# A two-layer kernel: second attention's end and both norms behind it by token tile, the transposed inputs' two parts on VectorE, two experts chosen by counting

## The chip, the cores and the metric

The kernel runs on the 8 cores of one Trainium2 chip, one batch element per core, with no traffic between cores. The time is the device time of the slowest core in microseconds (us). Engines: TensorE (PE; its weight loads PEld), VectorE (DVE), ScalarE (ACT), GpSimd (POOL), and SyncE (SP), which issues DMAs.

## What is computed

Four blocks, each added to `x` (256 tokens of 128 features per core; a context of 512 tokens):

```python
x = x + _L0_xattn_ref(_layernorm(x, axis=-1), ctx_1024, ctx_1024, ...)   # 16 heads, learned temperature
x = x + _L0_ffn_ref(_layernorm(x, axis=-1), ...)                          # top-1 of 8 experts
x = x + _L1_xattn_ref(ctx_1024, _layernorm(x, axis=-1), mask_BxS2_bk1, ...)
x = x + _L1_ffn_ref(_layernorm(x, axis=-1), ...)
```

The change touches the end of the third block and the whole fourth. The third is an attention of 8 heads of 64 over 768 keys (512 of the context, 256 of the tokens); its output is projected and normed before it is added:

```python
out = jnp.einsum('bhij,bhjd->bhid', attn, v)
out = out.transpose(0, 2, 1, 3).reshape(b, m, INNER)
out = out @ Wo
return layernorm(out, ln_o_g, ln_o_b)
```

The fourth chooses two of 8 experts by softmax score plus a bias (the earlier expert wins a tie), weights them by their scores, and adds a shared expert:

```python
scores = jax.nn.softmax(logits.astype(jnp.float32), axis=-1)
_, sel = jax.lax.top_k(scores + expert_bias[None, :], K)
top_scores = jnp.take_along_axis(scores, sel, axis=-1)
```

Every expert is `silu(x @ w1) * (x @ w3) @ w2`. The kernel computes all eight and the shared one for all tokens and weights them by gates that are zero for the experts not chosen.

## The kernel before

One program per engine, written by hand; the order on an engine is the order of the code, and engines meet at semaphores alone. `Steps` counts VectorE's own instructions on one semaphore: `mark` counts one, `wait` waits for all marked ones, `wait(later=1)` for all but the last, `done` does both. An instruction that needs its predecessor's result waits that way even on the same engine.

Tokens are two tiles of 128 (`QT = 2`, index `q`). The heads of the second attention go in pairs `c` (0 to 3), and its work in 16 units `u` (head, token tile). `score(u)` makes the scores, `row_min` on VectorE their minimum, `exps` on ScalarE the weights, `transposes(u)` turns them for the next product, and both engines copy them out (`eT`). `values(c, part)` (L1470) multiplies a pair's turned weights by the values: 12 matmuls with 256 columns (both token tiles) and 64 outputs, the two heads of the pair on the two halves of the partitions. ScalarE's `output_copy(c)` (L1559) brings the result to SBUF. `project(c)` (L1493) multiplies it by `Wo`: four matmuls of 128 columns, one for each head and token tile. VectorE's `add_heads(c)` (L1667) scales each by the head's reciprocal sum and adds it to `y`: four updates of 128 x 128.

At the end: transposes of unit 15, `project(2)`, then `values(3, ...)` and `project(3)` for both token tiles at once. Then the output norm: `token_stats` on VectorE (L566, `bn_stats` for each tile and `bn_aggr` for each), `root` on ScalarE (L901), centring and gain, reciprocal (L907), and the sum into `X`. Then, in `experts1_vector`, the same for the norm ahead of the experts (statistics, root, reciprocal, `normed` L578). Each semaphore there is raised once, for both tiles.

Meanwhile TensorE runs `keep_busy(nc, t, 26, 3)` (L1750): 26 matmuls of 512 columns on zeros. Then it transposes both tiles of the normed tokens (L1753). The transposed input `XnT` is kept in two parts, high (rounded to fp32r) and low (what the rounding left): ScalarE casts the high part out of PSUM (L1799), VectorE subtracts it for the low part (L1819). The second attention's own input, the latents, is made the same way (ScalarE L1539, VectorE L1617). A product of two such inputs is three matmuls (`product`, L110): high by high, high by low, low by high.

Experts: `up(e)` is two products of 256 columns (six rows), `down(e)` two matmuls of 128 columns. TensorE runs `up(0)` with the router inside it, `up(1)` to `up(3)`, and then `down(e)` and `up(e+4)` in turn. Between them stand ScalarE's silu (L1808) and VectorE's `hidden(e)` (L1825), which multiplies the two halves; `down(e)` waits for it. VectorE's `add(e)` weights and adds.

The router on VectorE (L1846 on): softmax, bias, and then twice `first_of_max` (L1276): row maximum, equality with it, product with a rank that falls with the expert's number, maximum of that, and equality, which leaves the first of the largest. Each is an instruction that waits for the one before. `hidden(0)` and `hidden(1)` stand between:

```python
first_of_max(st, nc, t, t["k1"], t["L"])
hidden(0)
st.done(nc.vector.scalar_tensor_tensor(t["L"][:, :, :], t["k1"][:, :, :], -3e38, t["L"][:, :, :], ALU.mult, ALU.add))
first_of_max(st, nc, t, t["k2"], t["L"])
hidden(1)
```

Of the kernel before, what the change touches and what calls it, by code (L numbers as in the profile page):

```python
# [82 lines left out]
class Steps:  # L83
# [96 lines left out]
def tensors(nc, es):  # L180
# [40 lines left out]
    t["OT0"] = t["front"][:, 0:QUADS * SQ].rearrange("p (k q) -> p k q", k=QUADS)  # L221
    t["masked"] = t["front"][:, 0:NK1].rearrange("p (a k) -> p a k", a=2)
    t["OT"] = [t["front"][:, NK1 + i * SQ:NK1 + (i + 1) * SQ] for i in range(2)]
    for n in ("ksum", "qsum"):
# [58 lines left out]
    two("gwp", [P, E0], F32R)  # L283
    for n in ("L", "ex", "base", "key", "k1", "k2", "G"):
        sb(n, [P, QT, E0])
# [41 lines left out]
def semaphores(nc, es):  # L327
    names = """
    first_loaded keys_loaded queries_loaded quads_loaded values_loaded consts_loaded late_loaded wqkv_loaded mask_loaded
    up0a_loaded up0b_loaded down0a_loaded down0b_loaded up1_loaded wod_loaded  # L330
    dve_steps pool_steps v0_set zeros_set eps_set
    x_stats x_root x_scale xn_ready w1c_ready bo_added xt_mm xt_ready k0_mm k0_high k_mm k_ready q_mm q_high q_ready v_mm v_out bq_ready k_whole q_whole
    c_stats c_scales cn_ready ct_mm ct_out lv_ready
    s1_mm s1_min e1_ready e1_used max_mm max_out max_rows0 max_rows1 f_ready first_sums features m1_mm g1 m2_mm g2 m3_mm
    logt_limits logt_ready invt_ready t_ready s2_mm e2_half e2_ready pv_mm ot0_out ot0_mm on_ready on_mm on_out wo0_mm x1_ready
    v1_mm v1_out k1_mm k1_high k1_low masked_ready wqkv_split
    x1_stats x1_root x1_scale xn1_ready xt1_mm xt1_high xt1_low gw_split l0_mm shifted0 exps0 gates0 gt_mm gt_out bias_mm
    w1_split h_mm h_out y_mm y_added x2_ready
    kc_moved pair1_moved pairs_moved qlow_zeroed qlow_ready
    x2_stats x2_root x2_scale xn2_ready lat_mm lat_high lat_low job_mm job_act job_dve  # L340
    s_mm s_min e_ready et_mm et_dve et_act pv1_mm ot_out wo1_mm y_added1 y_stats y_root y_scale x3_ready
# [941 lines left out]


def router_weights(dve, st, nc, w, wp, done):
    st.done(nc.vector.tensor_copy(wp[0][:, :], w[:, :]))
    nc.vector.tensor_tensor(wp[1][:, :], w[:, :], wp[0][:, :].bitcast(F32), ALU.subtract).then_inc(done, 1)
# [76 lines left out]

def values1_bank(c):

    return 0 if c == IC - 1 else 6


def project_bank(c):  # L1370

    return 1 if c == IC - 1 else 6

# [9 lines left out]
def attention1_tensor(pe, nc, t, s):  # L1383
# [109 lines left out]
    def project(c):  # L1493
# [4 lines left out]
        for r in range(2):  # L1498
            for q in range(QT):
                mm = nc.tensor.matmul(ps[:, project_bank(c) + r, (QT + q) * P:(QT + q + 1) * P], t["OT"][c % 2][r * DH:(r + 1) * DH, q * P:(q + 1) * P],  # L1500
                                      t["wo"][r * DH:(r + 1) * DH, c, :], start=True, stop=True)
            mm.then_inc(s["wo1_mm"], 1)
    for n in range(EARLY):
        job(n)
# [3 lines left out]
    for u in range(UNITS):  # L1508
# [10 lines left out]
        if u >= 8 and u % 4 == 0:  # L1519
            project(u // 4 - 2)  # L1520

    project(IC - 2)
    for part in range(3):
        values(IC - 1, part)
    project(IC - 1)


def attention1_scalar(act, nc, t, s):
# [30 lines left out]
    def output_copy(c):  # L1559
        act.wait_ge(s["pv1_mm"], c + 1)  # L1560
        if c >= 2:
            act.wait_ge(s["wo1_mm"], 2 * (c - 1))
        nc.scalar.copy(t["OT"][c % 2], ps[:, values1_bank(c), 0:SQ]).then_inc(s["ot_out"], 1)

# [20 lines left out]
    load_table(nc, t, ACT.Sqrt, 8)  # L1585
    output_copy(IC - 1)
    root(act, nc, t, t["yr1"], t["ymv"][:, :, 1], s["y_stats"], s["y_root"])


def attention1_vector(dve, st, nc, t, s):  # L1590
# [123 lines left out]
    inverse_sums(IC - 1)  # L1714
    for c in range(IC - 2, IC):
        add_heads(c)

    st.wait()
    token_stats(dve, st, nc, t["y"], t["ystats"], t["ymv"], QT, s["y_stats"], last_ready=(s["y_added1"], IC))
    dve.wait_ge(s["y_stats"], 1)  # L1720
    for q in range(QT):
        st.mark(nc.vector.scalar_tensor_tensor(t["y"][:, q, :], t["y"][:, q, :], t["ymv"][:, q, 0:1], t["gout"], ALU.subtract, ALU.mult))
    st.wait()
    inverse_root(dve, nc, t["yrstd"], t["yr1"], s["y_root"], s["y_scale"])
    dve.wait_ge(s["y_scale"], 1)
# [68 lines left out]
def experts1_scalar(act, nc, t, s):  # L1794
    ps = t["ps"]
    root(act, nc, t, t["r1"], t["mv"][:, :, 1], s["x3_stats"], s["x3_root"])
    load_table(nc, t, ACT.Exp, 9)
    act.wait_ge(s["xt3_mm"], 1)
    nc.scalar.copy(t["XnTp"][0][:, :], ps[:, 7, 0:SQ]).then_inc(s["xt3_high"], 1)  # L1799

    act.wait_ge(s["shifted1"], 1)
# [9 lines left out]
def experts1_vector(dve, st, nc, t, s):  # L1811
    ps = t["ps"]
    st.wait()
    token_stats(dve, st, nc, t["X"], t["stats"], t["mv"], QT, s["x3_stats"], last_ready=(s["x3_ready"], 1))
    dve.wait_ge(s["x3_stats"], 1)
    inverse_root(dve, nc, t["rstd"], t["r1"], s["x3_root"], s["x3_scale"])
    normed(dve, nc, t, t["Xn"], t["X"], t["mv"], t["rstd"], QT, s["x3_scale"], s["xn3_ready"])
    dve.wait_ge(s["xt3_high"], 1)
# [8 lines left out]
    def add(e):  # L1827
# [122 lines left out]
```

## Time and profile before

| | |
|---|---|
| median of 3 runs | 182.69 us (182.61 to 183.33) |
| the profiled execution | 182.73 us, span 180.9 us on the slowest core |
| spans of the eight cores | 180.3 to 180.9 us |
| TensorE, VectorE, ScalarE, GpSimd busy | 173.0, 111.2, 116.5, 51.5 us |
| of TensorE's time, matmuls on zeros (L121) | 163 of 1155, 43.6 us |

The time holds some 1.8 us more than the span, from the first to the last instruction of the program. Busy is the time in which an engine executes; waits and DMA issues don't count. A row of TensorE is one pass; a float32 matmul leaves two of them. In the chain of waits each step is followed back to what released it, or to the instruction before it on its engine.

### The profile page before, as it was taken

Reading aid. Unit: us, or ns where it says so; the run is one execution under the profiler, and the core shown is the slowest. Engines: PE = TensorE matmul, PEld = TensorE weight load, DVE = VectorE, ACT = ScalarE, POOL = GpSimd, SP = SyncE. Lnnn points to the kernel's source line nnn. Section 1 sums busy time; section 2 is a strip of 40 time slices with the busy share of each in tenths; the row PEclk is TensorE's granted clock in tenths of the full one; section 3 lists DMA queues with packets and bytes.
Section 4 is the critical chain, followed back from the end, with each engine's and each line's share of the span. In section 5 each row is a group of like instructions: output and inputs, shape, how many; then the busy total and the mean of one; then the engine's idle time right before and its main releaser. Section 6 shows DMA issues by size and latency. Waiting matters only on the chain.

```text
span 180.9 us, 3175 instructions; the slowest of 8 cores (180.3 to 180.9 us)
## 1 busy us (share of the span) xinstructions
PE 173.0 (96%) x1155; PEld 116.6 (64%) x1155; DVE 111.2 (61%) x289; ACT 116.5 (64%) x220; POOL 51.5 (28%) x71
## 2 busy tenths in 40 slices
PE   7989999999999999999999999998999999899892
PEld 2534454453445555669999986787777776647891
DVE  2399999899942202572314163987758575384884
ACT  3739899889969797484453657558765673515530
POOL 4059996899960000006843110000000000000000
PEclk9999999999999999999999999999999999999999
DMA  5999800000007000948400000253000000000000
GB/s 145 230 337 327 285 7 5 4 0 0 0 5 228 33 4 7 268 149 174 87 4 0 0 0 5 58 117 87 0 4 0 0 0 0 4 0 4 2 0 29
DMA packets 4407, 11.80 MB, mean 65 GB/s; under 512 B 520, under 2 KB 2216, under 8 KB 3752
## 3 DMA queue, kind: packets, MB, share of 16 engines
q1 hardware_dynamic: 4392, 11.60, 22.7%
q8 instruction: 9, 0.15, 0.3%
q14 instruction: 6, 0.05, 0.1%
HBM read 9.09 MB, written 0.13 MB: 51 GB/s over the span
## 4 chain that ended last, share of the span: by engine, by line
PE 84%; DVE 8%; ACT 3%; issue 2%; DVEq 0%; ACTq 0%
PE ps L121 21%; PE ps L110 16%; PE ps L1224 8%; PE ps L1488 7%; PE ps L639 5%; PE ps L1465 5%; PE ps L738 4%; PE ps L694 4%; PE ps L1452 2%; PE ps L603 2%; PE ps L1453 2%; PE ps L1783 1%; DVE e1all L1659 1%; PE ps L613 1%; DVE On L1682 1%
## 5 line engine op out<-in xcount | busy, mean ns | idle before, releaser
L121 PE MATMUL ps<-zeros 128*128 128x512 bf16 x163 | 43.6, 399 | 1.2 <-DVE zeros L1073 1.2
L121 PEld LDWEIGHTS ps<-zeros 128*128 128x128 bf16 x163 | 14.9, 101 | 20.4 <-issue 7.2
L970 ACT ACTIVATE e1all<-ps,minv 128x512 f32<-128x512 f32 x32 | 20.4, 695 | 4.0 <-DVE minv L1091 4.0
L1556 ACT ACTIVATE e1all<-e1all,mn 128x768 f32<-128x768 f32 x16 | 15.0, 937 | 11.0 <-DVE mn L1659 10.8
L110 PE MATMUL ps<-XnTp,W1p 128*128 128x256 f32 x150 | 21.8, 290 | 0.1
L1143 DVE BATCH_NORM_STATS2 bst<-e1all 128x6 f32<-128x512 f32 x32 | 20.5, 681 | 0.7 <-ACT e1all L970 0.5
L1091 DVE TENSOR_REDUCE minv<-ps 128x2 f32<-128x1024 f32 x16 | 19.3, 1212 | 0.6 <-PE ps L639 0.5
L110 PEld LDWEIGHTS ps<-XnTp,W1p 128*128 128x128 f32 x150 | 18.9, 189 | 1.1 <-ACT XnTp L1253 0.5
L1261 ACT ACTIVATE e1all<-ps,late 128x256 f32<-128x256 f32 x32 | 12.5, 472 | 9.4 <-PE ps L110 9.4
L451 POOL TENSOR_TENSOR W1p<-W1raw,W1p 128x512 fp32r<-128x512 f32 (+1 forms) x10 | 15.5, 1545 | 0.8
L1224 PE MATMUL ps<-W,e1all 128*128 128x128 f32 x128 | 15.6, 276 | 0.0
L1659 DVE CUSTOM_DVE_ANT_0 e1all<-ps,front 128x768 f32<-128x768 f32 x16 | 15.2, 948 | 0.4 <-PE ps L110 0.3
L1224 PEld LDWEIGHTS ps<-W,e1all 128*128 128x128 f32 x128 | 14.9, 192 | 0.1
L898 ACT ACT_TABLE_LOAD x11 | 14.1, 1283 | 0.9 <-PEq L1943 0.7
L1465 PE MATMUL ps<-first,e1all 128*128 128x128 f32 x96 | 13.4, 276 | 0.5 <-ACT e2all L1580 0.5
L1465 PEld LDWEIGHTS ps<-first,e1all 128*128 128x128 f32 x96 | 10.9, 141 | 2.9 <-issue 1.8
L1331 DVE SCALAR_TENSOR_TENSOR first<-ps,G,first 128x128 f32<-128x128 f32 x14 | 4.3, 346 | 13.6 <-PE ps L1224 13.6
L639 PE MATMUL ps<-K,Q 24*128 24x512 f32 x32 | 10.9, 441 | 0.6 <-DVE Q L1071 0.6
L445 POOL TENSOR_TENSOR ex<-base,ex 128x16 f32<-128x16 f32 x1 | 2.9, 2934 | 28.9 <-DVE ex L1317 28.9
L639 PEld LDWEIGHTS ps<-K,Q 24*128 24x128 f32 x32 | 4.4, 183 | 6.6 <-issue 3.0
L694 PEld LDWEIGHTS ps<-Q,K 25*128 25x128 f32 x64 | 5.9, 183 | 4.3 <-issue 2.1
L450 POOL CAST W1p<-W1raw 128x512 fp32r<-128x512 f32 (+1 forms) x10 | 7.2, 716 | 4.8 <-PE ps L110 2.4
(239 smaller groups left out, 309.2 us busy)
## 6 DMA issues: line engine op xcount, KB each, us to landing
W1raw<-in_eW SPq DMA_DIRECT2D x2, 1024.0 KB, 12.5
W<-in_eW SPq DMA_DIRECT2D x2, 1024.0 KB, 11.4
W1raw<-in_up SPq DMA_DIRECT2D x1, 1152.0 KB, 6.4
e1all<-in_wod SPq DMA_DIRECT2D x1, 832.0 KB, 8.6
e2all<-in_wqkv SPq DMA_DIRECT2D x1, 768.0 KB, 9.2
Kc<-e2all SPq DMA_DIRECT2D x2, 384.0 KB, 4.4
Kc<-Kc SPq DMA_DIRECT2D x1, 384.0 KB, 3.9
late<-in_late SPq DMA_DIRECT2D x1, 352.5 KB, 14.4
```

What stands on the lines that cost most here:

```text
L110: mm = nc.tensor.matmul(out, lhsT(i), rhs(j), start=(n == 0), stop=(n == len(PASSES) - 1))
L121: nc.tensor.matmul(t["ps"][:, bank, :], t["zeros"][:, 0:P], t["zeros"][:, :], start=True, stop=True)
L451: return nc.gpsimd.tensor_tensor(low, raw, high.bitcast(F32), ALU.subtract)
L639: mm = nc.tensor.matmul(ps[:, 2 * (h % 2) + q, :], t["Q1"][base:base + ROWS, quad, q * P:(q + 1) * P], t["K1"][base:base + ROWS, quad, :], ...
L898: nc.scalar.activation(t["unused"][:, n:n + 1], t["eps"][:, 0:1], function)
L970: a = nc.scalar.activation(t["e1"][h % NE1ST][:, q, :], ps[:, 2 * (h % 2) + q, :], ACT.Exp, scale=-1.0, bias=t["minv"][h // GH][:, h % SID ...
L1091: nc.vector.tensor_reduce(t["minv"][h // GH][:, h % SIDE, h % GH // SIDE, :], ps[:, 2 * (h % 2):2 * (h % 2) + QT, :], AX.X, ALU.min).then_ ...
L1143: ins = nc.vector.bn_stats(t["bst"][h // GH][:, column(h) % GH * QT + q, :], t["e1"][h % NE1ST][:, q, :])
L1224: mm = nc.tensor.matmul(ps[:, down0_bank(e, i), i * P:(i + 1) * P], t["hT"][(e % 2) * FC + f][:, i * P:(i + 1) * P], t["W2"][:, e, f, :], ...
L1465: mm = nc.tensor.transpose(ps[:, 4 + j // 3, (j % 3) * P:(j % 3 + 1) * P], t["eA"][u % 2][:, j // 3, (j % 3) * P:(j % 3 + 1) * P], t["iden ...
L1556: nc.scalar.activation(e, e, ACT.Exp, scale=-1.0, bias=t["mn"][:, u % 2:u % 2 + 1], accum_out=t["den1"][:, u:u + 1]).then_inc(s["e_ready"], 1)
L1659: nc.vector.tensor_tensor_reduce(t["eA"][u % 2], ps[:, 2 * (u % 2):2 * (u % 2) + 2, 0:HALFK], t["masked"], 1.0, 3e38, ALU.add, ALU.min, t[ ...
```

## The change

Four edits.

1. The last pair's values and projection go by token tile, into PSUM banks of their own: 12 matmuls of 128 columns for tile 0 right behind the last transposes, then `project(2)`, half of tile 1's 12, tile 0's projection, the other half, tile 1's projection. ScalarE copies 128 columns at a time. The table load of ScalarE stays ahead of these copies.
2. Both norms go by token tile: updates, statistics, roots, reciprocals, sums and normed tokens, in an order written out in `last_norms`, tile 1 a few steps behind tile 0. Semaphores are raised once for each tile. TensorE runs 13 matmuls on zeros instead of 26, transposes tile 0 when that is ready, runs one more, transposes tile 1, and runs 2 instead of 3 ahead of the experts.
3. The high part of the transposed input is copied by VectorE instead of ScalarE, for the latents (`LTp`) and for the experts (`XnTp`).
4. The two experts are found by counting: for each expert, how many others have a larger biased score, or an equal one and an earlier place; the gate is the score where that count is under 2. Both `hidden(0)` and `hidden(1)` follow the gates.

```diff
+    def last_values(q, part):
+        c = IC - 1
+        if part == 0:
+            pe.wait_ge(s["et_dve"], UNITS - QT + q + 1)
+            pe.wait_ge(s["et_act"], UNITS - QT + q + 1)
+            pe.wait_ge(s["s_min"], UNITS)
+        for j in range(part * KJ // 2, (part + 1) * KJ // 2):
+            for r in range(2):
+                mm = nc.tensor.matmul(ps[r * DH:(r + 1) * DH, LAST_VALUES[q], 0:P], t["V1"][:, j, 2 * c + r, :],
+                                      t["eT"][c % 2][:, j, r, q * P:(q + 1) * P], start=(j == 0), stop=(j == KJ - 1))
...
+    for part in range(2):
+        last_values(0, part)
     project(IC - 2)
-    for part in range(3):
-        values(IC - 1, part)
-    project(IC - 1)
+    last_values(1, 0)
+    last_project(0)
+    last_values(1, 1)
+    last_project(1)
...
-    act.wait_ge(s["lat_mm"], 1)
-    nc.scalar.copy(t["LTp"][0][:, SK:NK1], ps[:, 7, 0:SQ]).then_inc(s["lat_high"], 1)
...
     load_table(nc, t, ACT.Sqrt, 8)
-    output_copy(IC - 1)
-    root(act, nc, t, t["yr1"], t["ymv"][:, :, 1], s["y_stats"], s["y_root"])
+    for q in range(QT):
+        act.wait_ge(s["pv1_last"], q + 1)
...
+        nc.scalar.copy(t["OT"][(IC - 1) % 2][:, q * P:(q + 1) * P], ps[:, LAST_VALUES[q], 0:P]).then_inc(s["ot_last"], 1)
+    for q in range(QT):
+        root_tile(act, nc, t, t["yr1"], t["ymv"], q, s["y_stats"], s["y_root"])
...
+    dve.wait_ge(s["lat_mm"], 1)
+    nc.vector.tensor_copy(t["LTp"][0][:, SK:NK1], ps[:, 7, 0:SQ]).then_inc(s["lat_high"], 1)
...
+    add_last(0)
     st.wait()
+    summed = sums(t["y"], t["ystats"], 0)
+    aggregate(t["ystats"], t["ymv"], 0, summed, s["y_stats"])
+    centred0 = centre(0)
+    add_last(1)
...
+    third(0, centred0)
+    centred1 = centre(1)
+    summed0 = sums3(0)
+    third(1, centred1)
+    aggregate(t["stats"], t["mv"], 0, summed0, s["x3_stats"])
+    summed1 = sums3(1)
+    aggregate(t["stats"], t["mv"], 1, summed1, s["x3_stats"])
+    norm(0)
+    norm(1)
...
-    keep_busy(nc, t, 26, 3)
-    pe.wait_ge(s["xn3_ready"], 1)
     for i in range(QT):
+        keep_busy(nc, t, (13, 1)[i], 3)
+        pe.wait_ge(s["xn3_ready"], i + 1)
         mm = nc.tensor.transpose(ps[:, 7, i * P:(i + 1) * P], t["Xn"][:, i, :], t["ident"][:, :])
     mm.then_inc(s["xt3_mm"], 1)
-    keep_busy(nc, t, 3, 3)
+    keep_busy(nc, t, 2, 3)
...
+def gates_of_two(st, nc, t):
+    other = t["L"][:, :, :].rearrange("p t (a j) -> p t a j", a=1).to_broadcast([P, QT, E1, E1])
+    own = t["L"][:, :, :].rearrange("p t (e a) -> p t e a", a=1).to_broadcast([P, QT, E1, E1])
+    greater, equal = (t["beats"][:, :, :, i, :] for i in range(2))
+    st.mark(nc.vector.tensor_tensor(equal, other, own, ALU.is_equal))
+    st.mark(nc.vector.tensor_tensor(greater, other, own, ALU.is_gt))
+    st.wait(later=1)
+    st.done(nc.vector.tensor_tensor(equal, equal, t["earlier"][:, :, :].rearrange("p (a e) j -> p a e j", a=1)
+                                    .to_broadcast([P, QT, E1, E1]), ALU.mult))
+    st.done(nc.vector.tensor_reduce(t["key"][:, :, :], t["beats"].rearrange("p t e i j -> p t e (i j)"), AX.X, ALU.add))
+    st.done(nc.vector.scalar_tensor_tensor(t["G"][:, :, :], t["key"][:, :, :], 2.0, t["ex"][:, :, :], ALU.is_lt, ALU.mult))
...
-    first_of_max(st, nc, t, t["k1"], t["L"])
-    hidden(0)
...
+    gates_of_two(st, nc, t)
+    for e in range(2):
+        hidden(e)
```

`earlier`, which the product of equals uses, is one comparison of the ranks (128 x 64), issued by VectorE ahead of its wait for the router's logits.

**Order on TensorE, from the transposes of unit 15 to the experts.** `ps<-W,V` and `ps<-e2all,V` are values, `ps<-e1all,front` projections, `ps<-zeros` matmuls on zeros, `ps<-first,Xn` the transposes of the normed tokens. Before:

```order
L1465 MATMUL ps<-first,e1all 128x128 x6
L1500 MATMUL ps<-e1all,front 128x128 x4
L1488 MATMUL ps<-W,V 64x256 x12
L1500 MATMUL ps<-e1all,front 128x128 x4
L121 MATMUL ps<-zeros 128x512 x26
L1753 MATMUL ps<-first,Xn 128x128 x2
L121 MATMUL ps<-zeros 128x512 x3
```

Now:

```order
L1499 MATMUL ps<-first,e1all 128x128 x6
L1544 MATMUL ps<-W,V 64x128 x12
L1531 MATMUL ps<-e1all,front 128x128 x4
L1544 MATMUL ps<-W,V 64x128 x6
L1554 MATMUL ps<-e1all,front 128x128 x2
L1544 MATMUL ps<-W,V 64x128 x6
L1554 MATMUL ps<-e1all,front 128x128 x2
L125 MATMUL ps<-zeros 128x512 x13
L1872 MATMUL ps<-first,Xn 128x128
L125 MATMUL ps<-zeros 128x512
L1872 MATMUL ps<-first,Xn 128x128
L125 MATMUL ps<-zeros 128x512 x2
```

Pair 2's projection (L1500 before, L1531 now) moved behind the values of tile 0, and the last projection is cut in two with half of tile 1's values between.

**Order on VectorE, both norms.** `On` is `y`, `first` is `X`. Before:

```order
L571 BN_STATS ystats<-On 128x6 x2
L574 BN_AGGR ymv<-ystats 128x2 x2
L1722 SCALAR_TENSOR_TENSOR On<-On,ymv,late 128x128 x2
L910 RECIPROCAL yrstd<-yr 128x2
L1728 SCALAR_TENSOR_TENSOR first<-On,yrstd,first 128x128 x2
L571 BN_STATS stats<-first 128x6 x2
L574 BN_AGGR mv<-stats 128x2 x2
```

Now, from tile 0's first aggregate on:

```order
L1805 BN_AGGR ymv<-ystats 128x2
L1810 SCALAR_TENSOR_TENSOR On<-On,ymv,late 128x128
L1794 SCALAR_TENSOR_TENSOR On<-ps,rz,On 128x128 x2
L1799 BN_STATS ystats<-On 128x6
L1805 BN_AGGR ymv<-ystats 128x2
L922 RECIPROCAL yrstd<-yr 128x1
L1818 SCALAR_TENSOR_TENSOR first<-On,yrstd,first 128x128
L1810 SCALAR_TENSOR_TENSOR On<-On,ymv,late 128x128
L1799 BN_STATS stats<-first 128x6
L922 RECIPROCAL yrstd<-yr 128x1
L1818 SCALAR_TENSOR_TENSOR first<-On,yrstd,first 128x128
L1805 BN_AGGR mv<-stats 128x2
```

Tile 1's updates (L1794) stand behind tile 0's statistics and centring; each pair of like instructions is now two apart.

**Order on VectorE, from the biased scores to the first products.** `L` is the biased scores, `front<-L` the two comparisons, `W1raw` the products of `hidden`. Now:

```order
L1968 TENSOR_TENSOR L<-ex,late 128x16
L1317 TENSOR_TENSOR front<-L 128x16x8
L1318 TENSOR_TENSOR front<-L 128x16x8
L1320 TENSOR_TENSOR front<-front 128x16x8
L1322 TENSOR_REDUCE key<-front 128x16
L1323 SCALAR_TENSOR_TENSOR G<-key,ex 128x16
L1939 TENSOR_TENSOR W1raw<-W1raw,ps 128x256 x3
```

Where five small instructions stood ahead of the first product and eight more ahead of the gates, five now stand ahead of both.

## Rows read from the trace of the kernel before

**Rows 1.** The page: TensorE's row, and its granted clock in 40 slices:

```profile
PE 173.0 (96%) x1155; PEld 116.6 (64%) x1155; DVE 111.2 (61%) x289; ACT 116.5 (64%) x220; POOL 51.5 (28%) x71
PEclk9999999999999999999999999999999999999999
```

**Rows 2.** Chain of waits: start us, us, engine, tile, line, count:

```profile
154.41 2.79 PE ps L1488 x24
157.64 0.72 PE ps L1500 x8
158.36 5.72 PE ps L121 x26
```

**Rows 3.** Timeline, second attention's end: start us, us, engine line op, count:

```profile
153.68 0.72 PE L1500 MATMUL ps<-e1all,front 64*128 64x128 f32 x8
154.29 1.28 ACT L898 ACT_TABLE_LOAD   x1
157.22 0.37 ACT L1563 COPY front<-ps 128x256 f32<-128x256 f32 x1 [1.43 <-PE ps L1488]
158.39 1.13 DVE L1682 SCALAR_TENSOR_TENSOR On<-ps,rz,On 128x128 f32<-128x128 f32 x4 [2.78 <-PE ps L1500]
```

**Rows 4.** Timeline of single stretches on TensorE, and a group's mean ns:

```profile
7.69 0.59 PE L613 MATMUL ps<-XnT,queries 128*128 128x256 f32 x2
...
147.96 0.82 PE L1465 MATMUL ps<-first,e1all 128*128 128x128 f32 x6
...
157.85 0.51 PE L1500 MATMUL ps<-e1all,front 64*128 64x128 f32 x6
...
L1465 PE MATMUL ps<-first,e1all 128*128 128x128 f32 x96 | 13.4, 276 | 0.5 <-ACT e2all L1580 0.5
```

**Rows 5.** Timeline, both norms on VectorE and ScalarE:

```profile
159.43 0.47 DVE L571 BATCH_NORM_STATS2 ystats<-On 128x6 f32<-128x128 f32 x2
160.16 0.29 ACT L904 ACTIVATE yr<-ymv,eps 128x2 f32<-128x2 f32 x1 [2.57 <-DVE ymv L574]
162.87 0.60 DVE L581 TENSOR_SCALAR Xn<-first,mv,rstd 128x128 f32<-128x128 f32 x2
```

**Rows 6.** Timeline, transposes of the normed tokens, high part:

```profile
163.92 0.38 PE L1753 MATMUL ps<-first,Xn 128*128 128x128 f32 x2
164.34 0.37 ACT L1799 CAST XnTp<-ps 128x256 fp32r<-128x256 f32 x1 [0.26 <-PE ps L1753]
```

**Rows 7.** Groups by line and shape, VectorE: busy us, mean ns, idle before:

```profile
L1152 DVE COPY front<-ps 128x256 f32<-128x256 f32 x4 | 1.7, 422 | 7.6 <-PE ps L738 7.6
L1169 DVE TENSOR_TENSOR On<-ps,rz 128x128 f32<-128x128 f32 x2 | 0.5, 284 | 0.0
...
L1331 DVE SCALAR_TENSOR_TENSOR first<-ps,G,first 128x128 f32<-128x128 f32 x14 | 4.3, 346 | 13.6 <-PE ps L1224 13.6
L1091 DVE TENSOR_REDUCE minv<-ps 128x2 f32<-128x1024 f32 x16 | 19.3, 1212 | 0.6 <-PE ps L639 0.5
```

**Rows 8.** Timeline, the choice of two experts and TensorE beside it:

```profile
167.37 0.18 DVE L1853 TENSOR_TENSOR L<-ex,late 128x16 f32<-128x16 f32 x1
168.62 0.42 DVE L1825 TENSOR_TENSOR W1raw<-W1raw,ps 128x256 f32<-128x256 f32 x1
169.09 0.71 PE L1783 MATMUL ps<-e1all,W1raw 128*128 128x128 f32 x4 [0.32 <-DVE W1raw L1825]
170.66 0.71 PE L1783 MATMUL ps<-e1all,W1raw 128*128 128x128 f32 x4 [0.16 <-DVE W1raw L1825]
171.93 0.61 PE L1783 MATMUL ps<-e1all,W1raw 128*128 128x128 f32 x4
```

**Rows 9.** Windows of cores 4 and 0 behind their last matmul: busy, PEclk:

```profile
177.50:179.10 1.60, 0.00 (x0) 0.00 (x0) 0.70 (x3) 0.00 (x0) 0.00 (x0) 1.00 0.00 0
179.20:180.60 1.40, 0.00 (x0) 0.00 (x0) 0.00 (x0) 0.00 (x0) 0.00 (x0) 0.50 0.31 88
...
177.40:180.40 3.00, 0.00 (x0) 0.00 (x0) 0.68 (x3) 0.00 (x0) 0.00 (x0) 1.00 0.15 44
```

More of the change, by code:

```diff
@@ L283, in tensors @@
     two("gwp", [P, E0], F32R)
-    for n in ("L", "ex", "base", "key", "k1", "k2", "G"):
+    for n in ("L", "ex", "base", "key", "k1", "G"):
         sb(n, [P, QT, E0])
@@ L904, in root, with root_tile, inverse_root_tile @@
     nc.scalar.activation(out[:, :], var, ACT.Sqrt, scale=scale, bias=t["eps"][:, eps:eps + 1]).then_inc(done, 1)
+def root_tile(act, nc, t, out, mv, q, stats, done):
+    act.wait_ge(stats, q + 1)
+    nc.scalar.activation(out[:, q:q + 1], mv[:, q, 1:2], ACT.Sqrt, bias=t["eps"][:, 0:1]).then_inc(done, 1)
+def inverse_root_tile(dve, nc, out, r, q, rooted, done):
+    dve.wait_ge(rooted, q + 1)
+    nc.vector.reciprocal(out[:, q:q + 1], r[:, q:q + 1]).then_inc(done, 1)
 def inverse_root(dve, nc, out, r, rooted, done):
@@ L1362 @@
 UNITS = H1 * QT
[L1365 to L1372, printed above, removed]
+LAST_VALUES, LAST_PROJECT = (0, 3), ((1, 2), (4, 5))
 def job_view(t, n):
@@ L1499, in project, with last_project @@
             for q in range(QT):
-                mm = nc.tensor.matmul(ps[:, project_bank(c) + r, (QT + q) * P:(QT + q + 1) * P], t["OT"][c % 2][r * DH:(r + 1) * DH, q * P:(q + 1) * P],
+                mm = nc.tensor.matmul(ps[:, 6 + r, (QT + q) * P:(QT + q + 1) * P], t["OT"][c % 2][r * DH:(r + 1) * DH, q * P:(q + 1) * P],
                                       t["wo"][r * DH:(r + 1) * DH, c, :], start=True, stop=True)
             mm.then_inc(s["wo1_mm"], 1)
+    def last_values(q, part):
[8 more added lines that the diff above has]
+                                      t["eT"][c % 2][:, j, r, q * P:(q + 1) * P], start=(j == 0), stop=(j == KJ - 1))
+        if part:
+            mm.then_inc(s["pv1_last"], 1)
+    def last_project(q):
+        c = IC - 1
+        pe.wait_ge(s["ot_last"], q + 1)
+        for r in range(2):
+            nc.tensor.matmul(ps[:, LAST_PROJECT[q][r], 0:P], t["OT"][c % 2][r * DH:(r + 1) * DH, q * P:(q + 1) * P],
+                             t["wo"][r * DH:(r + 1) * DH, c, :], start=True, stop=True).then_inc(s["wo1_last"], 1)
     for n in range(EARLY):
@@ L1562, in output_copy @@
             act.wait_ge(s["wo1_mm"], 2 * (c - 1))
[L1563 removed]
+        nc.scalar.copy(t["OT"][c % 2], ps[:, 6, 0:SQ]).then_inc(s["ot_out"], 1)
     act.wait_ge(s["kc_moved"], 3 * 16)
@@ L1714, in attention1_vector, with last_norms, add_last, sums @@
     inverse_sums(IC - 1)
-    for c in range(IC - 2, IC):
-        add_heads(c)
+    add_heads(IC - 2)
+    last_norms(dve, st, nc, t, s)
+def last_norms(dve, st, nc, t, s):
+    ps, c = t["ps"], IC - 1
+    def add_last(q):
+        for r in range(2):
+            dve.wait_ge(s["wo1_last"], 2 * q + r + 1)
+            if r:
+                st.wait()
+            else:
+                dve.wait_ge(s["y_added1"], c)
+            u = 4 * c + r * QT + q
+            st.mark(nc.vector.scalar_tensor_tensor(t["y"][:, q, :], ps[:, LAST_PROJECT[q][r], 0:P], t["rz1"][:, u:u + 1], t["y"][:, q, :],
+                                                   ALU.mult, ALU.add))
+    def sums(src, stats, q):
+        st.mark(nc.vector.bn_stats(stats[:, q, :], src[:, q, :]))
+        return st.n
+    def aggregate(stats, mv, q, summed, done):
+        st.wait_for(summed)
+        nc.vector.bn_aggr(mv[:, q, :], stats[:, q, :]).then_inc(done, 1)
+    def centre(q):
+        dve.wait_ge(s["y_stats"], q + 1)
+        st.mark(nc.vector.scalar_tensor_tensor(t["y"][:, q, :], t["y"][:, q, :], t["ymv"][:, q, 0:1], t["gout"], ALU.subtract, ALU.mult))
+        return st.n
+    def third(q, centred):
+        inverse_root_tile(dve, nc, t["yrstd"], t["yr1"], q, s["y_root"], s["y_scale"])
+        st.wait_for(centred)
+        dve.wait_ge(s["y_scale"], q + 1)
+        nc.vector.scalar_tensor_tensor(t["X"][:, q, :], t["y"][:, q, :], t["yrstd"][:, q:q + 1], t["X"][:, q, :],
+                                       ALU.mult, ALU.add).then_inc(s["x3_ready"], 1)
+    def norm(q):
+        inverse_root_tile(dve, nc, t["rstd"], t["r1"], q, s["x3_root"], s["x3_scale"])
+        dve.wait_ge(s["x3_scale"], q + 1)
+        nc.vector.tensor_scalar(t["Xn"][:, q, :], t["X"][:, q, :], t["mv"][:, q, 0:1], t["rstd"][:, q:q + 1], ALU.subtract,
+                                ALU.mult).then_inc(s["xn3_ready"], 1)
+    def sums3(q):
+        dve.wait_ge(s["x3_ready"], q + 1)
+        return sums(t["X"], t["stats"], q)
+    add_last(0)
@@ L1795, in experts1_scalar @@
     ps = t["ps"]
-    root(act, nc, t, t["r1"], t["mv"][:, :, 1], s["x3_stats"], s["x3_root"])
+    for q in range(QT):
+        root_tile(act, nc, t, t["r1"], t["mv"], q, s["x3_stats"], s["x3_root"])
     load_table(nc, t, ACT.Exp, 9)
-    act.wait_ge(s["xt3_mm"], 1)
-    nc.scalar.copy(t["XnTp"][0][:, :], ps[:, 7, 0:SQ]).then_inc(s["xt3_high"], 1)
     act.wait_ge(s["shifted1"], 1)
@@ L1812, in experts1_vector @@
     ps = t["ps"]
[L1813 to L1817, printed above, removed]
+    dve.wait_ge(s["xt3_mm"], 1)
+    nc.vector.tensor_copy(t["XnTp"][0][:, :], ps[:, 7, 0:SQ]).then_inc(s["xt3_high"], 1)
     dve.wait_ge(s["xt3_high"], 1)
```

39 lines of the change are left out of this document (17 added, 22 removed).

## The prediction

> **What bounds the kernel now.** I read the page first: TensorE is busy for 96% of the span at a granted clock in the top class in every slice, so at full speed, 2.4 GHz [rows 1]. That share says little here, since matmuls on zeros count in it. The chain of waits tells where the end is set: in the stretch that the change touches it runs over the last pair of heads' values, the projection, and then 26 matmuls on zeros that take 5.72 us [rows 2]. Nobody needs those; they stand beside the norms on VectorE and ScalarE. So the stretch has three parts: the attention's end on TensorE, the norms, and the experts, where TensorE goes from one `down` to the next in 1.27 us when nothing holds it [rows 8].
>
> **Durations.** The timeline gives what I replay below. A float32 matmul is two rows (a transpose one). A row of 128 columns shows as 0.27 us and starts (0.82 − 0.27)/5 = 0.11 us after the one before it; of 256 columns that makes 0.22, and two of them end in 0.59 [rows 4]. The values' matmuls fill half the array's columns (64 outputs), and two rows run side by side: 24 rows of 256 columns end in 2.79 us, where one after the other they would need 5.3; so 12 pairs at 0.22 [rows 2]. The projections, on half the array's rows, do the same with 128 columns: eight rows, the second pair 0.21 us behind the first, then a pair every (0.51 − 0.27)/2 = 0.12 us at most [rows 2, 4]. On VectorE an update of 128 columns takes 0.35 us [rows 7], four independent ones 1.13 us, so 0.26 us apart [rows 3]. One that needs its predecessor waits for its end and a hand-over: the five small steps between the scores' last step and the first product take 168.62 − 167.55 = 1.07 us at 0.17 each, so 0.035 us a hand-over [rows 8].
>
> **Attention's end on TensorE (moved).** The last pair's values become two lots of 12 matmuls of 128 columns. I take 0.11 us a pair, the projections' pace, and 0.2 us for a group's second pair and for each change of kind; the values' own 0.22 for 256 columns is the other end. Values of token tile 0 take the place of pair 2's projection at 153.68 [rows 3]; their last pair starts at 155.01. That projection now stands behind them: 155.21 to 155.63. Half of tile 1's values: to 156.50. Projection of tile 0: 156.70 to 157.17. The rest: to 157.76, landed 158.03. ScalarE's copy of 128 columns costs under the 0.37 us of 256 [rows 3]; I take 0.27. Projection of tile 1: 158.39 to 158.87. Now the last projection ends at 157.64 + 0.72 = 158.36 [rows 2]. So TensorE ends 0.5 us later, but tile 0 is there 1.2 us sooner. The table load on ScalarE ends at 155.57 [rows 3] and would delay tile 0's copy to some 155.8; TensorE asks for it at 156.7, so it costs nothing.
>
> **Norms (moved).** Pair 2's four updates on VectorE now wait for 155.92 and end at 157.13, level with tile 0's projection; before, they were long done. From there I lay the instructions out in the new order: updates of tile 0 157.22 and 157.60, statistics 157.99 (0.28, two in 0.47) and 158.31 (0.17), centring 158.51, updates of tile 1 158.92 (TensorE's 158.87 decides) and 159.30, its statistics 159.69 and 160.00, reciprocal 160.12, sum of tile 0 160.32, centring of tile 1 160.59, second statistics of tile 0 160.86, reciprocal and sum of tile 1 161.06 and 161.26, the rest of the statistics 161.53 to 162.15, reciprocal and norm of tile 0 162.08 and 162.29, of tile 1, behind ScalarE's root, 162.55 and 162.75, end 163.09 [durations: rows 3, 5, 7]. The roots of 0.29 us [rows 5] run beside tile 1's work, all but the last. Now the norm ends at 162.87 + 0.60 = 163.47 [rows 5]. **Gain 0.38 us** only: halving the tiles adds an instruction for each statistic, reciprocal and root, and the updates of one tile depend on each other.
>
> **Zeros.** Now the transposes start at 163.92, 0.45 us behind the norm, since the 26 matmuls on zeros end only then; they land at 164.30 [rows 5, 6]. With 13, TensorE is free at 161.6 and waits. Tile 0 is transposed at 162.7, tile 1 from 163.15 to 163.48. **Gain 0.44 us more**, 0.82 so far.
>
> **Two parts on VectorE.** ScalarE's conversion takes 0.37 us [rows 6], a VectorE copy of the same shape out of PSUM 0.42 [rows 7]: **0.05 us lost**, and 0.05 again at the second attention's start, where the same edit stands. Here the gain of a free ScalarE (its table load would otherwise end at about 163.6) is in the sum as no further delay. The Trainium skill (VectorE: DVE Perf Modes, section on the TRN2 errata) gives fixed costs plus a rate for both engines out of PSUM; an estimate from its figures is 0.39 us against 0.36, and the sum would be 0.03 us better. The rows have both durations, so they decide.
>
> **Counting.** Behind the biased scores stood five small steps before the first product (167.55 to 168.62, 1.07 us [rows 8]). Now stand two comparisons and a product of 128 elements, one reduction of 256 and a small product. 128 elements take 0.28 us, independent ones 0.2 apart [rows 7]. The reduction is not in the trace: its bounds are 0.17 us, about the smallest instruction there [rows 8], and 1.21 us, that of 1024 elements [rows 7]; by the copy of 256 elements I take 0.42. Sum 0.04 + 0.20 + 0.20 + 0.28 + 0.46 + 0.20 + 0.04 = 1.42 us: the first product comes **0.35 us later**. TensorE waits for it already (0.32 us idle [rows 8]), so this is on the path. In return the second product follows at once. Between first and second `down` lie 1.57 us now, and without a wait, as from second to third, 1.27 [rows 8]: **gain 0.30 us**. What the other five steps and both merges cost VectorE was otherwise hidden by TensorE and stays worth nothing. The comparison of ranks stands in VectorE's wait for the router and costs nothing; without that cover, 0.2 us.
>
> **Sum.** −0.82 + 0.05 + 0.35 − 0.30 + 0.05 = −0.67 us. The profiled execution took 182.73 us (span 180.9), 0.04 over the median of the runs, so 182.06 in its terms and **182.0 us** against the median of 182.69. A measurement of this kernel tells some 0.5% (0.9 us) from no change; this is 0.37%.
>
> **Rivals.**
> - *Counting costs no time on the path* (the reduction near its lower bound, comparisons overlapping better) and the norms' chain runs 0.1 us tighter: 182.02 − 0.35 = 181.65. For it: the small steps of 0.17 us are nearly all fixed cost. Against: 128 elements already show 0.28.
> - *The clock falls.* TensorE sits idle from 161.6 to 162.7, then has two transposes, three matmuls on zeros, and the router's thin rows. For it: on core 4 the last matmul ended at 177.4, and by 179.2 the clock stood at 0.50 of full speed, 1.2 GHz; against: on core 0 it stayed at 1.00 for 3 us [rows 9], and idle stretches such as the 0.32 us ahead of the first `down` left it alone [rows 1, 8]. Of an expert's 1.27 us some 0.8 are its six `up` rows; those of the first four, some 3 us, would take up to twice as long, while 0.7 us hides in the wait for the counting: 0 to 2.3 us more. I take 0.8, nearer the lower end, since on core 4 too the clock held well into the idle time. That makes 182.8. One core of eight is enough. The Trainium skill (TensorE: Matmul & The Clock Gate, section on why this matters for kernels) warns that idle gaps between bursts bring the lower clock back; by that rule this case would give the time just worked out.
> - *Slower: the half-width rows don't pair.* At 128 columns the two halves of the array would take turns, bound by weight loads: a pair then takes 0.22 us instead of 0.11, and 24 pairs lie on the path (tile 0's delay pair 2's updates too). +2.6 us, so 184.6. It turns the change slower from 0.14 us a pair on. Against: the projections, which load weights twice as wide, pair at 0.11 [rows 4].
> - *The split norms bring nothing*, because added waits cost each step 0.03 us more over some 20 steps: 182.6.
>
> **Chances.** Forecast 0.50, cheap counting 0.18, clock 0.18, no pairing 0.06, no gain from the norms 0.08. The first case alone spreads by 0.25 us (the reduction, changes of kind). Range 181.5 to 183.0: it takes in all but the unpaired rows and a clock low for longer. Faster than by 0.5% (under 181.78): the cheap counting and a tail of the forecast, 0.25. Slower by 0.5% (over 183.6): no pairing and a long low clock, 0.10. Same: 0.65.
>
> **What would show it.** Values of tile 0 in 1.5 us on TensorE; pair 2's updates about 1.5 us later than now and end to end with tile 0's; second tile's norm done near 163.1; transposes landed near 163.5, the clock at 1.00 on all cores through 169; the reduction near 0.4 us and the first product 1.4 us behind the scores; then 1.27 us from the first `down` to the second. Wrong if pairs start over 0.14 us apart, if any core shows the clock below 1.00 between 163 and 170, or if the first `down` comes before 168.3.

## The result and the profile after

The changed kernel takes 181.98 us (median of seven runs, 181.67 to 182.16), the kernel before 182.69 (seven runs). The ratio is 0.9957, 95% interval 0.9945 to 0.9968: 0.71 us less, forecast was 0.69. The interval lies clear of 1, but like the forecast the step is under the 0.5% that the prediction takes as the least that tells. Medians are of all executions, while ratios and the counts of cores further on leave out those more than 1.5% slower than the fastest of their kernel (one each of e3, e6, e12 and the kernel before). The profiled execution took 181.67 us; the spans of its cores are 179.4 to 179.9.

The page after has TensorE less busy, at full clock in every slice, as [rows 1] was:

```profile
PE 169.7 (94%) x1157; PEld 115.5 (64%) x1166; DVE 112.2 (62%) x286; ACT 116.4 (65%) x221; POOL 51.6 (29%) x71
PEclk9999999999999999999999999999999999999999
```

The chain of waits of the slowest core answers to [rows 2]. The zeros between the last projection and the transposes are gone from it; VectorE's steps are there instead, and further on those of the counting:

```profile
153.65 1.46 PE ps L1544 x24
155.11 0.65 PE ps L1531 x8
...
157.84 0.27 ACT front L1644
158.16 0.54 PE ps L1554 x4
158.72 0.35 DVE On L1794
...
162.20 0.35 DVE Xn L1825
162.60 0.33 PE ps L1872
162.93 0.21 PE ps L125
163.15 0.26 PE ps L1872
163.43 0.43 DVE XnTp L1931
...
167.01 0.20 DVE front L1318
167.22 0.21 DVE front L1320
167.45 0.43 DVE key L1322
167.91 0.18 DVE G L1323
168.11 0.43 DVE W1raw L1939
168.59 0.71 PE ps L1902 x4
```

The timeline of the norms' start on VectorE, and of the transposes and the first `down`s on TensorE:

```profile
155.84 1.13 DVE L1743 SCALAR_TENSOR_TENSOR On<-ps,rz,On 128x128 f32<-128x128 f32 x4 [1.78 <-PE ps L1531]
157.07 0.80 DVE L1794 SCALAR_TENSOR_TENSOR On<-ps,rz,On 128x128 f32<-128x128 f32 x2
...
162.60 0.33 PE L1872 MATMUL ps<-first,Xn 128*128 128x128 f32 x1 [1.04 <-DVE Xn L1825]
...
168.59 0.71 PE L1902 MATMUL ps<-e1all,W1raw 128*128 128x128 f32 x4 [0.69 <-DVE W1raw L1939]
169.06 0.96 PE L114 MATMUL ps<-XnTp,W1p 128*128 128x256 f32 x6
169.86 0.60 PE L1902 MATMUL ps<-e1all,W1raw 128*128 128x128 f32 x4
...
171.02 0.61 PE L1902 MATMUL ps<-e1all,W1raw 128*128 128x128 f32 x4
```

Pair 2's updates (L1743) and tile 0's (L1794) stand end to end, and TensorE is idle for 1.04 us ahead of the transposes and for 0.69 ahead of the first `down`.

The cores of one execution reach this part up to 1.5 us apart, so I compare stretches and not times. This table has, for each kernel, the median over the eight cores of the profiled execution; the first stretch starts with the last of unit 15's transposes on TensorE, "the norm's end" is that of the last normed tile on VectorE, "first", "second" and "third" are the starts of the first three `down`s, and the last stretch ends with the last matmul. Where the clock is full the cores agree to 0.02 us in each, to 0.07 in the last; in the two rows marked * most cores had a lower clock.

| us | to the norm's end | to the transposes' end | to the first `down` | first to second | second to third | to the last matmul | sum |
|---|---|---|---|---|---|---|---|
| before | 9.99 | 0.83 | 4.79 | 1.57 | 1.26 | 5.83 | 24.27 |
| after | 9.64 | 0.38 | 5.20 | 1.26 | 1.16 | 5.82 | 23.47 |
| e5, before with 24 zeros | 9.99 | 0.49 | 4.79 | 1.58 | 1.27 | 5.83 | 23.95 |
| e6, before with counting | 9.99 | 0.83 | 5.15 | 1.26 | 1.17 | 5.85 | 24.24 |
| e1, product ahead | 9.63 | 0.38 | 4.84 | 1.26 | 1.16 | 5.84 | 23.14 |
| e2, two maxima | 9.63 | 0.38 | 4.84 | 1.57 | 1.26 | 5.83 | 23.53 |
| e3, high part on ScalarE | 9.63 | 0.38 | 5.55 | 1.26 | 1.16 | 5.83 | 23.82 |
| e7, wait order | 9.39 | 0.38 | 5.20 | 1.26 | 1.16 | 5.84 | 23.24 |
| e8, attention whole | 10.63 | 0.38 | 5.21 | 1.26 | 1.16 | 5.84 | 24.47 |
| e11, e1 with 17 zeros | 9.64 | 0.38 | 4.85 | 1.27 | 1.16 | 5.82 | 23.12 |
| e9, all edits | 9.39 | 0.38 | 5.21 | 1.26 | 1.16 | 5.83 | 23.24 |
| e4, 4 zeros * | 9.63 | 0.63 | 6.85 | 1.16 | 1.16 | 5.82 | 25.12 |
| e12, 9 zeros * | 9.64 | 0.38 | 6.43 | 1.17 | 1.16 | 5.84 | 24.64 |

### The profile page after: what moved, and what is told of

Read it like the earlier page. It is cut to its first block, busy times and chain, and to the rows that moved or that the text cites. A ratio compares the mean times of both kernels' runs of the same rounds, so it can differ in the third digit from the quotient of the medians.

```text
span 179.9 us, 3187 instructions; the slowest of 8 cores (179.4 to 179.9 us)
## 1 busy us (share of the span) xinstructions
PE 169.7 (94%) x1157; PEld 115.5 (64%) x1166; DVE 112.2 (62%) x286; ACT 116.4 (65%) x221; POOL 51.6 (29%) x71
## 4 chain that ended last, share of the span: by engine, by line
PE 82%; DVE 10%; ACT 3%; issue 3%; DVEq 0%; ACTq 0%
PE ps L125 17%; PE ps L114 16%; PE ps L1242 8%; PE ps L645 6%; PE ps L1519 5%; PE ps L1499 5%; PE ps L744 4%; PE ps L700 4%; PE ps L1486 2%; PE ps L609 2%; PE ps L1544 2%; PE ps L1902 2%; PE ps L1487 2%; DVE e1all L1720 1%; PE ps L619 1%
## 5 line engine op out<-in xcount | busy, mean ns | idle before, releaser
L125 PE MATMUL ps<-zeros 128*128 128x512 bf16 x141 | 39.0, 402 | 1.9 <-DVE zeros L1091 1.2
L125 PEld LDWEIGHTS ps<-zeros 128*128 128x128 bf16 x150 | 13.7, 102 | 18.7 <-issue 7.2
```

Source lines behind the costliest of these rows:

```text
L125: nc.tensor.matmul(t["ps"][:, bank, :], t["zeros"][:, 0:P], t["zeros"][:, :], start=True, stop=True)
```

## The experiments

Every ratio is to the kernel before, run beside it on the same chip; its medians were 182.70 to 182.74 us. "A core fell" stands for a core whose granted clock, in the mean over its span, is 0.995 or less.

**The counting and what it delays (e1, e2, e6).** In e1 the first product stands inside the counting (`between` is `hidden(0)`).

```diff
                                     .to_broadcast([P, E1, E1]), ALU.mult))
+    between()
     st.done(nc.vector.tensor_reduce(t["key"][:, :, :], ...
```

> The changed kernel with hidden(0) placed inside the counting, ahead of its reduction, where no instruction waits for the gates. My theory: the counting's five steps delay the first down by 0.43 us (reduction, small product and their hand-overs: 0.42 + 0.17 + 2 x 0.034, less the place of one hidden) and nothing else holds it, so about 181.55 us against 181.98 of the changed kernel and 182.69 of the kernel before (ratio to before 0.9938 instead of 0.9961). Rival: TensorE's wait is for something else, or the delay is given back later because VectorE's adds fall behind; then no change from 181.98.

181.82 us, ratio 0.9954 [0.9942, 0.9965]: hardly better than the change. Yet the first `down` came 0.36 us sooner (4.84 for 5.20), as forecast but for 0.07, since the product then waits for ScalarE's silu. The wait in e1, on the slowest core:

```profile
167.65 0.42 DVE L1940 TENSOR_TENSOR W1raw<-W1raw,ps 128x256 f32<-128x256 f32 x1 [0.34 <-ACT W1raw L1926]
```

While the silu stands where it does, the product can't come sooner, however cheap the choice of experts is, and the kernel before was already close to this floor. There the silu ends at 168.52 and the last small step at 168.58, and the product starts at 168.62:

```profile
168.15 0.37 ACT L1808 ACTIVATE W1raw<-ps 128x256 f32<-128x256 f32 x1
168.41 0.17 DVE L1282 TENSOR_TENSOR k<-key,kmx 128x16 f32<-128x16 f32 x1
```

The rest of e1's gain was lost elsewhere: in the profiled execution two of the eight cores had half the clock behind the transposes. The windows of cores 0 and 5, with the columns of [rows 9] (the clock is the number ahead of the last two):

```profile
core 0: us, PE busy (x) PEld busy (x) DVE busy (x) ACT busy (x) POOL busy (x), PEclk, DMA share, GB/s
161.00:164.40 3.40, 2.21 (x13) 1.34 (x13) 2.28 (x10) 2.07 (x4) 0.00 (x0) 1.00 0.01 2
164.40:168.00 3.60, 3.27 (x27) 3.07 (x28) 2.54 (x12) 2.84 (x7) 0.00 (x0) 1.00 0.02 5
...
161.00:164.40 3.40, 2.18 (x12) 1.16 (x11) 2.47 (x11) 2.08 (x4) 0.00 (x0) 0.99 0.01 2
164.40:168.00 3.60, 3.60 (x19) 3.60 (x19) 2.08 (x11) 2.28 (x5) 0.00 (x0) 0.54 0.02 5
```

From the first transpose to the first `down` core 0 took 5.62 us and core 5 6.69: 1.06 more. Such a core shows 0.99 or a little less in the mean over its span. In the five executions 9 of 40 cores did, with a mean span of 179.98 us, against 179.28 for the others. The slowest core is the time. e2 undoes the counting:

```diff
-    gates_of_two(st, nc, t)
-    for e in range(2):
-        hidden(e)
+    first_of_max(st, nc, t, t["k1"], t["L"])
+    hidden(0)
...
```

> The changed kernel with the counting undone: the two maxima one after the other, with hidden(0) and hidden(1) between them as before. My theory: the first down comes 0.35 us sooner and the second waits 0.30 us again, so 181.93 us, within 0.1 of the changed kernel (ratio to before 0.9958): counting as placed here is worth nothing. Rival: counting is what brings the gain, since eight small steps fewer stand on VectorE's path; then this goes back by 0.3 us or more, to 182.3 or later.

182.10 us, 0.9964 [0.9952, 0.9977]; 0.06 us more than the change in the table's sum. The first `down` comes 0.36 sooner and the second waits again.

> The kernel before with the counting alone. My theory: first down 0.35 us later, the second's wait of 0.30 us gone, 182.78, within 0.1 of the kernel before. Rival: the counting brings a gain of its own, 182.4 or better. Here no idle time stands ahead of the transposes, so no core should show a lower clock (none at 0.995 or below).

182.63 us, 0.9995 [0.9986, 1.0005]; 0.36 lost, 0.31 won at the second `down`, and 0.10 at the third, which nobody had forecast. No core fell. By the table's sums counting is worth 0.03 (e6) to 0.06 us (e2), on cores at full clock.

**What keeps ScalarE out of the way (e3).** The two lines of the high part move back to ScalarE, `dve.wait_ge(s["xt3_mm"], 1)` to `act`, the copy to `nc.scalar.copy`.

> The changed kernel with the high part of the experts' input back on ScalarE. My theory: ScalarE's table load for the exponential, behind the last root, ends at 163.9 us there, so its cast starts about 0.5 us later than VectorE's does now, and the time is 0.4 to 0.5 us worse than 181.98: 182.4. Rival: the table load isn't in the way (the cast waits for the transposes alone); then ScalarE's shorter copy makes it 0.05 us better, 181.93.

182.41 us, 0.9995 [0.9967, 1.0023]. The stretch to the first `down` grew by 0.35 us, a little less than forecast, and 24 of 88 cores had a lower clock. So by the stretches this edit is worth half of the change's gain. The ratio says more, nearly all of it, but three executions weigh in it that took 183.7 us and over, each with a core at 0.98 (a fourth, of 184.94 us, has three such cores). The median is 0.32 us under that of the kernel before.

**The zeros' overrun (e5).** In the kernel before, `keep_busy(nc, t, 26, 3)` becomes 24.

> The kernel before with 24 matmuls on zeros instead of 26. My theory: two of them (0.22 us each) only held the transposes back behind the finished norm, so it gains 0.43 us, 182.3 against 182.73, on every core, and the clock stays at 1.00 since TensorE still isn't idle ahead of the transposes. Rival: ScalarE's table load ends no sooner, and what the transposes gain is lost in a wait for the cast on ScalarE; then 182.7, no change.

182.30 us, 0.9975 [0.9966, 0.9983]: 0.44 us from the medians, 0.32 from the stretches, for a forecast of 0.43. About half of the change's gain was to be had by changing one number.

**The attention's end (e8).** `last_values_whole` is one lot of 12 matmuls of 256 columns behind pair 2's projection:

```diff
-    for part in range(2):
-        last_values(0, part)
     project(IC - 2)
-    last_values(1, 0)
-    last_project(0)
-    last_values(1, 1)
-    last_project(1)
+    last_values_whole()
+    for q in range(QT):
+        last_project(q)
```

> The changed kernel with the attention's end as before (pair 2's projection first, the last pair's values with 256 columns for both token tiles, one copy of 256 columns on ScalarE), the norms still by tile, and 23 matmuls on zeros so that TensorE's idle time stays short. My theory: VectorE's updates of tile 0 then start 1.4 us later (158.4 instead of 157.0), the chain behind them is as long, so the norms end 1.0 to 1.4 us later than in the changed kernel: 183.1, slower than the kernel before by 0.4. Rival: the split of the norms alone is worth the 0.3 us, since tile 1's updates no longer wait for TensorE; then 182.3 or better.

182.90 us, 1.0012 [1.0004, 1.0021]: 0.2 us more than before. The norms end 0.99 us later than in the change and 0.64 later than before. So the norms by tile don't pay alone: they lose 0.64 us, and the attention's end by tile, put ahead of them, wins 0.99. The attention's end by tile without the norms by tile was not run.

**Two waits on one step (e7).** The instruction of a step carries one wait for another engine's semaphore, the rest stand ahead of it. e7 changes which:

```diff
+        dve.wait_ge(s["y_scale"], q + 1)
         st.wait_for(centred)
-        dve.wait_ge(s["y_scale"], q + 1)
```

> The changed kernel with the same waits, but in the three kinds of steps of the norms that wait for two semaphores (updates of the last pair, centring, sum) the one that comes last rides on the instruction itself and the other stands ahead of it. Theory: where the late one stands in an instruction of its own, the step starts 0.10 us behind its release instead of 0.034, at four places, so the second tile's norm ends 0.14 to 0.28 us sooner; the mean span of undisturbed cores falls from 179.77 to about 179.6. Rival: the 0.10 us is the cost of having two waits, whichever comes last; then no change, 179.77.

181.78 us, 0.9948 [0.9934, 0.9961]; the norm ends 0.24 us sooner, mean span 179.48. The reciprocal of tile 0 and the sum that needs it, in the changed kernel:

```profile
159.98 0.13 DVE L922 RECIPROCAL yrstd<-yr 128x1 f32<-128x1 f32 x1
160.22 0.35 DVE L1818 SCALAR_TENSOR_TENSOR first<-On,yrstd,first 128x128 f32<-128x128 f32 x1
```

and in e7:

```profile
160.09 0.13 DVE L922 RECIPROCAL yrstd<-yr 128x1 f32<-128x1 f32 x1
160.25 0.35 DVE L1819 SCALAR_TENSOR_TENSOR first<-On,yrstd,first 128x128 f32<-128x128 f32 x1
```

From the reciprocal's end to the sum's start 0.11 us became 0.03.

**The clock (e4, e12, e10, e11).** All four change the 13 in `keep_busy(nc, t, (13, 1)[i], 3)`, e11 in the kernel of e1, the others in the changed one.

> The changed kernel with 4 matmuls on zeros instead of 13 ahead of the transposes, so that TensorE stands idle for some 3 us instead of 1. Theory A: idle TensorE costs nothing here, the clock holds; then 181.98, no change, and the granted clock is 1.00 on every core. Theory B, the rival of the prediction by which the clock falls: with three times the idle time some core shows 0.5 to 0.9 behind the transposes, and the time is worse by 0.8 us or more, 182.8 to 184.

184.22 us, 1.0077 [1.0065, 1.0089]. Theory A is out, and B's range ended 0.2 us too low. TensorE's idle time and three windows of the slowest core:

```profile
161.98 0.47 PE L1872 MATMUL ps<-first,Xn 128*128 128x128 f32 x1 [2.99 <-DVE Xn L1825]
...
161.00:164.40 3.40, 2.42 (x9) 1.42 (x9) 2.25 (x10) 2.07 (x4) 0.00 (x0) 0.52 0.01 2
164.40:168.00 3.60, 3.60 (x19) 3.60 (x18) 1.93 (x10) 1.98 (x5) 0.00 (x0) 0.50 0.02 5
168.00:172.00 4.00, 4.00 (x23) 4.00 (x23) 2.23 (x7) 1.07 (x3) 0.00 (x0) 0.58 0.00 0
```

> The changed kernel with 9 matmuls on zeros instead of 13: TensorE's idle time ahead of the transposes is 1.9 us, between the 1.05 of the changed kernel (6 of 56 cores with a lower clock) and the 3.0 of e4_four_zeros (40 of 40). My theory: whether a core falls is a matter of chance that grows with the idle time, so a third to two thirds of the cores show a lower clock, nearly every execution has some, and the time is 182.3 to 183. Rival: a fall needs more idle time than this and those 6 cores had another reason; then as in the changed kernel, 182.0, with a tenth of the cores.

183.86 us, 1.0064 [1.0051, 1.0077]: both lines missed, more cores fell than I had thought, and further. In the profiled execution core 5 stayed at 1.00 through the same 1.9 us of idle time behind which core 4 stood at 0.50. Cores 4 and 5:

```profile
164.40:168.00 3.60, 3.60 (x18) 3.60 (x18) 1.71 (x11) 1.55 (x3) 0.00 (x0) 0.50 0.02 5
...
164.40:168.00 3.60, 2.99 (x25) 2.78 (x24) 2.73 (x13) 2.52 (x6) 0.00 (x0) 1.00 0.02 5
```

> The changed kernel with 17 matmuls on zeros instead of 13, nothing else. In its seven executions 6 of 56 cores showed a clock of 0.99 and were 0.3 us longer in the mean (the wait for the counting hides the rest). My theory: none falls, the mean span stays 179.8, and the slowest core gains 0.1 us at most: 181.9. Rival: the fuller stretch delays the transposes and costs 0.1 us or more: 182.1.

181.94 us, 0.9958 [0.9946, 0.9970]. No core fell, mean span 179.68.

> e1_product_ahead with 17 matmuls on zeros instead of 13 ahead of the transposes, so that TensorE's idle time there shrinks from 1.05 us to about 0.2. In e1 the cores at full clock had a mean span of 179.28 us, 0.49 under those of the changed kernel, but 9 of 40 showed 0.99 and were 0.7 us longer, and the slowest core counts. Theory: the idle time pulls the clock down on some cores, and without it none falls; all cores at 0.996 or above, mean span 179.3, time 181.5. Rival: the falls come from elsewhere (the chip's load, the experts' own pace); then a fifth of the cores falls again and the time stays at 181.8.

**181.47 us, 0.9930 [0.9915, 0.9944]**, the fastest here. No core fell, mean span 179.27. The 0.36 us that e1 had won on full-clock cores now reaches the time, with nothing changed against e1 but four matmuls on zeros. All executions together, by the idle time ahead of the first transpose:

| idle us | kernels | cores with 0.995 or less |
|---|---|---|
| 0 | before; e5; e6 | 1 of 448; 0 of 96; 0 of 96 |
| 0.16 to 0.28 | e9; e10; e11; e8 | 0 of 40; 0 of 40; 0 of 48; 0 of 88 |
| 0.81 | e7 | 0 of 48 |
| 1.05 | after; e2; e1 | 6 of 56; 2 of 40; 9 of 40 |
| 1.05, and 0.35 more behind the transposes | e3 | 24 of 88 |
| 1.91 | e12 | 32 of 40 |
| 2.99 | e4 | 40 of 40 |

**All edits at once (e9).**

> e11_ahead_17_zeros with three more edits: the waits in the order of e7_wait_order, the latents' high part back on ScalarE, and 16 matmuls on zeros (the norms end 0.24 us sooner, so 17 would reach into them). My theory: the gains add, since they lie one behind the other on the path: 181.47 - 0.25 - 0.06 = 181.15 us, mean span 178.95, no core below 0.996. Rival: 16 zeros overrun, or the latents' part was hidden by TensorE; then 181.4.

181.64 us, 0.9945 [0.9933, 0.9957]: both theories missed. The norm ended 0.24 us sooner and the latents' first product 0.06 sooner, as meant, and no core fell; but the first `down` came 0.37 us later than in e11. VectorE's first product of the slowest core is where it is lost, in e9:

```profile
167.09 0.29 DVE L1320 TENSOR_TENSOR front<-front 128x128 f32<-128x128 f32 x1
168.08 0.42 DVE L1941 TENSOR_TENSOR W1raw<-W1raw,ps 128x256 f32<-128x256 f32 x1 [0.71 <-ACT W1raw L1927]
```

and in e11:

```profile
167.16 0.28 DVE L1320 TENSOR_TENSOR front<-front 128x128 f32<-128x128 f32 x1
167.78 0.42 DVE L1940 TENSOR_TENSOR W1raw<-W1raw,ps 128x256 f32<-128x256 f32 x1 [0.34 <-ACT W1raw L1926]
```

The silu that it waits for starts 0.15 us behind L1320's start in both kernels (ScalarE's own rows, 167.24 and 167.31), so the wait is over at the same point, and the product starts 0.37 us later all the same, on all eight cores. I can't say why. A wait for code is not shown either: on core 5 a DMA load of instructions (0.01 MB) lies at 168.7 us in e9's trace and at 162.4 in e11's, but in e9 that is 0.6 us behind the product's start, and in the kernel before one lies at 169.6, where VectorE's steps follow each other without a gap. It stays open.

## Why the prediction was right, point by point

- **Attention's end.** Pairs at 128 columns start 0.109 us apart; 24 rows took 1.46 us in the chain where 1.53 had been laid out (in a group of values the second pair is 0.16 behind the first, not 0.2). Pair 2's updates started at 155.84 and were end to end with tile 0's. e8 shows what the edit is worth with the norms by tile, 0.99 us. The rival of unpaired rows is out.
- **Norms.** Gain 0.35 us for a forecast of 0.38. Two sizes were off and cancelled: four steps with two waits lost 0.24 us by their order (e7), a mechanism near the fourth rival's, and TensorE's groups, ScalarE's copies (0.25 and 0.27 us) and the reciprocals of one column (0.13) gave it back.
- **Zeros.** From norm to transposes' end 0.83 became 0.38 us: 0.45 won for a forecast of 0.44. The zeros themselves account for 0.34 of it (e5, 0.83 to 0.49); the other 0.11 goes with transposing tile 0 while tile 1 is still being normed.
- **Two parts on VectorE.** e2 has it by itself: 4.84 against 4.79 us, 0.05 as forecast, and 0.06 for the latents. The table load that it steps out of the way of is worth 0.35 (e3).
- **Counting.** Product 0.36 us later (0.35), reduction 0.42 (0.42), second `down` 0.31 sooner (0.30). The step that was wrong is "without a wait, as from second to third, 1.27": that second `down` had itself waited, and the four rows of a `down` that waited take 0.71 us, of one that didn't 0.60. The pace without a wait is 1.16 us, so the third came 0.10 sooner. Counting is not 0.05 worse but 0.03 to 0.06 better. The rival of cheap counting is out, as the first product did come 0.36 later. In the kernel before it stood close to the silu's floor (e1), so with the silu where it is, 0.36 is also the most that any cheaper way of choosing could have won back.
- **Sum.** −0.35 − 0.45 + 0.05 + 0.36 − 0.31 − 0.10 + 0.06 = −0.74 us by the stretches, −0.71 by the medians.
- **The clock.** "1.00 on all cores through 169" holds for the profiled execution only. In four of the seven executions one or two cores had 0.99, which the prediction had named as a sign of being wrong: this part was wrong, and its rival partly right. It cost little, as the rival had reckoned (it let 0.7 us hide in the wait for the counting): those cores' mean span was 180.1 us against 179.8, near the 0.37 that is left of 1.06 when 0.69 us of idle time ahead of the first `down` take their share. The third `down`, 0.10 sooner, and these cores, a few tenths longer, are both missing from the forecast and pull its number opposite ways; that it fits to 0.02 us is luck. The argument that the clock had held on core 0 for 3 us [rows 9] was too weak: from one execution it took for a rule what is a matter of chance. The Trainium skill (TensorE: Matmul & The Clock Gate, section on why this matters for kernels) says that idle gaps between bursts bring the lower clock back; e4 and e12 agree with it, with 40 and 32 of 40 cores.

## What to carry to other kernels

Read the pace of a stretch from a repetition that waited for nothing: the one behind a wait carries its restart. Matmuls that only keep TensorE busy are best counted out to end just ahead of the work that they wait for; too many are a delay on every core, too few a lower clock on some, which one profile can miss, so look at the clock of every core in every execution. And where a wait swallows a cost, as the counting's did the clock's here, the cost comes back when the wait is removed.

## What the runs showed of the hardware

- An instruction of VectorE that waits for its engine's own counter and another semaphore starts 0.03 us behind the release if the late one rides on it, and 0.10 if the late one is a wait of its own ahead of it; at four places 0.24 us (e7).
- On half the array's columns two float32 matmuls of 128 columns run side by side, a pair every 0.109 us.
- A clock at half speed behind the transposes costs 1.06 us up to the first `down` (e1), 0.7 in the span; the same idle time of 1.9 us left one core at 1.00 and had another at 0.50 (e12).
- The same wait, released at the same point, let VectorE go 0.37 us apart in two kernels that differ only earlier in the program (e9, e11).
